# A four-layer graph network on one core: weights loaded by layer, one product taken out, and a new order of the work on four engines

## The edit

The 29 loads become four groups with a semaphore each; only the first group (4 loads) is issued ahead of the first period, and the others stand in periods 0, 1 and 2 of the same queue, behind that period's loads of x and adj. The making of the folded weights is cut into pieces that stand in periods 0 to 3 of TensorE, VectorE and ScalarE; the filter's logarithm there needs two more table loads on ScalarE. The product that counts each node's neighbours (adj by a column of ones) is gone, and with it the second column of the reciprocal; the check on nodes without neighbours now reads the sum of the softmax alone. On VectorE, the steps of each chain (sum, statistics, variance, ...) are separate calls, placed between the tiles and other chains. On TensorE and ScalarE the order of the calls changes. On GpSimd the mask is made between the two steps of the inverse deviation.

The diff, cut to its core (the pieces left out are the bodies of the other weight steps, moved as they were, and VectorE's helpers split into single steps):

```diff
-        weights = [(ident[:, :], ident_in), (heads[:, :], heads_in), (w0x[:, 0:F], W0), (w1x[:, 0:F], W1),
-                   (raw[:, 0, :], W_l), (raw[:, 1, :], W_r), (win[:, :], w_in2f), (w1f[:, :], fw1),
...
-        LOADS = len(weights)
+        weights0 = [(ident[:, :], ident_in), (w0x[:, 0:F], W0),
+                    (vec[:, 0:1], a0.rearrange("(f k) -> f k", k=1)[0:F]),
+                    (vec[:, 1:2], a0.rearrange("(f k) -> f k", k=1)[F:2 * F])]
+        weights1 = [(w1x[:, 0:F], W1),
+                    (vec[:, 2:3], a1.rearrange("(f k) -> f k", k=1)[0:F]),
+                    (vec[:, 3:4], a1.rearrange("(f k) -> f k", k=1)[F:2 * F])]
+        weights2 = [(vec[FH * h:FH * (h + 1), 7:8], w_attn.rearrange("(f k) -> f k", k=1)) for h in range(H)]
+        weights2 += [(raw[:, 0, :], W_l), (raw[:, 1, :], W_r), (heads[:, :], heads_in)]
+        weights3 = [(radial[:, 0:1], widths.rearrange("(f k) -> f k", k=1)),
+                    (radial[:, 1:2], offsets.rearrange("(f k) -> f k", k=1)),
...
-            for to, source in weights:
-                sp.dma_start(to, source).then_inc(s_w, 16)
-
-
-            for k in range(4):
-                sp.sem_inc(s_store[k], 16)
...
+                if u == 0:
+                    load(weights1, s_w1)
+                if u == 1:
+                    load(weights2, s_w2)
+                if u == 2:
+                    load(weights3, s_w3)
+
+            load(weights0, s_w0)
+            for k in range(4):
+                sp.sem_inc(s_store[k], 16)
...
-            pe.wait_ge(s_w, 16 * LOADS)
...
+            def turn_weights0():
+                pe.wait_ge(s_w0, 16 * len(weights0))
+                nc.tensor.transpose(T[:, 0:F], w0x[:, 0:F], ident[:, :]).then_inc(s_wT, 1)
...
+            def turn_weights2(u):
+                if u != 1:
+                    return
+                pe.wait_ge(s_ws1, 1)
+                pe.wait_ge(s_scl, 1)
+                nc.tensor.transpose(T[:, 0:F], raw[:, 4, :], ident[:, :])
+                nc.tensor.transpose(T[:, F:2 * F], raw[:, 5, :], ident[:, :])
+                nc.tensor.transpose(T[:, 2 * F:3 * F], raw[:, 1, :], ident[:, :]).then_inc(s_wlr, 1)
...
-                mm(X0[:, 0:F + 1], prob0[:, a.slot2, :], h0[:, a.slot2, 0:F + 1], start=True, stop=True)
-                mm(X0[:, F + 1:F + 2], adj_a[:, a.offset % ADJ_RING, :], ones[:, 0:1], start=True, stop=True)\
+                mm(X0[:, 0:F + 1], prob0[:, a.slot2, :], h0[:, a.slot2, 0:F + 1], start=True, stop=True)\
...
             def period(u):
                 transpose_probs(at(u, 5), 1)
+                filter_values(u)
+                columns0(u)
+                turn12(u)
                 pair_sums(u - 1, 7)
+                project12(u)
                 finish_scores(at(u, 4), 0)
-                turn12(u)
-                near3(at(u, 7))
+                out1_matrices(u)
                 project0(at(u, 0))
-                project12(u)
                 attend2(at(u, 5))
                 pair_sums(u, 0)
                 pair_sums(u, 1)
                 turn_back2(at(u, 5))
+                turn_weights2(u)
+                turn_weights1(u)
+                near3(at(u, 7))
+                attend0(at(u, 0))
                 pair_sums(u, 2)
-                attend0(at(u, 0))
+                row_factors(at(u, 1))
                 pair_sums(u, 3)
-                row_factors(at(u, 1))
                 finish_scores(at(u, 4), 1)
+                filter_hidden(u)
                 transpose_probs(at(u, 4), 0)
+                columns1(u)
                 pair_sums(u, 4)
                 attend1(at(u, 1))
+                pair_sums(u, 5)
                 turn0(at(u, -1))
-                pair_sums(u, 5)
                 pair_sums(u, 6)
-
+                output_row(u)
+
+            turn_weights0()
...
-            nc.scalar.preload_act_table_set("natural_log_exp_and_others")
-            act.wait_ge(s_w, 16 * LOADS)
...
+            def filter_softplus(u):
+                if u != 2:
+                    return
+                act.wait_ge(s_hidb, 1)
+                nc.scalar.preload_act_table_set("natural_log_exp_and_others")
+                A(filt[:, 2:4], filt[:, 0:2], ACT.Abs).then_inc(s_soft, 1)
+                act.wait_ge(s_soft, 1)
+                A(filt[:, 2:4], filt[:, 2:4], ACT.Exp, scale=-1.0).then_inc(s_soft, 1)
+                act.wait_ge(s_soft, 2)
+                A(filt[:, 4:6], filt[:, 2:4], ACT.Ln, bias=1.0).then_inc(s_soft, 1)
+                nc.scalar.preload_act_table_set("exp_and_others")
...
             def period(u):
+                relu_mix1(at(u, 2))
+                filter_radial(u)
                 copy_turned0(at(u, 0))
-                relu_mix1(at(u, 2))
+                copy_turned12(u)
+                tiles(u, 0)
+                tiles(u, 1)
                 copy_probs(at(u, 5), 1)
-                tiles(u, 0)
-                copy_turned12(u)
-                tiles(u, 1)
-                scores0(at(u, 0))
                 copy_projected(u)
+                copy_h0(at(u, 0))
+                tiles(u, 2)
+                tanh_scores0(at(u, 0))
                 copy_attended2(at(u, 5))
-                tiles(u, 2)
+                exp_scores0(at(u, 0))
                 tiles(u, 3)
                 factors1(at(u, 1))
+                tiles(u, 4)
+                relu_attended2(at(u, 5))
+                copy_near3(at(u, 7))
                 exps(at(u, 4), 0)
-                copy_near3(at(u, 7))
-                relu_attended2(at(u, 5))
-                tiles(u, 4)
                 tiles(u, 5)
+                tiles(u, 6)
                 copy_probs(at(u, 4), 0)
-                tiles(u, 6)
                 copy_nbr1(at(u, 1))
                 exps(at(u, 4), 1)
                 tiles(u, 7)
+                filter_softplus(u)
...
+            def weights0_ready():
+                dve.wait_ge(s_wT, 1)
+                V.tensor_copy(raw[:, 2, :], T[:, 0:F]).then_inc(s_wTC, 1)
+                dve.wait_ge(s_wa, 1)
+                V.tensor_copy(wcol[:, 0:2], T[:, 256:258]).then_inc(s_own, 1)
+                dve.wait_ge(s_own, 1)
+                V.tensor_copy(w0x[:, F:F + 1], wcol[:, 1:2])
+                V.tensor_copy(src0[:, :], bcast(wcol[:, 0:1], [F, N])).then_inc(s_ws0, 1)
...
+            def recip0(a):
+                if not a.there():
+                    return
+                wait(dve, s_at0, a.count(plus=1))
+                V.reciprocal(recip_all[:, a.columns(1)], X0[:, 0:1]).then_inc(s_rs0, 1)
             def add0(a):
                 if not a.there():
                     return
-                u = a.offset
-                wait(dve, s_at0, a.count(plus=1))
-                V.reciprocal(recip_all[:, u, :], X0[:, 0:2 * F + 2].rearrange("p (k f) -> p k f", k=2)[:, :, 0])\
-                    .then_inc(s_rs0, 1)
                 wait(dve, s_rs0, a.count(plus=1))
-                V.scalar_tensor_tensor(sum0(a), X0[:, 1:F + 1], recip_all[:, u, 0:1], xin[:, a.slot4, :],
+                V.scalar_tensor_tensor(sum0(a), X0[:, 1:F + 1], recip_all[:, a.columns(1)], xin[:, a.slot4, :],
                                        ALU.mult, ALU.add).then_inc(s_sm0, 1)
...
             def period(u):
-                variance(at(u, 6), 16, u, 2, s_st2, s_ag2)
+                leaky1(at(u, 2))
+                filter_scaled(u)
+                tiles(u, 0)
                 check_adj(at(u, 0))
-                add1(at(u, 2))
-                tiles(u, 0)
+                variance2(at(u, 6), u)
                 tiles(u, 1)
                 tiles(u, 2)
+                add1(at(u, 2))
                 tiles(u, 3)
-                exponents1(at(u, 1), at(u, LAG))
+                max1(at(u, 1), at(u, LAG))
                 most(at(u, 4), 0)
-                variance(at(u, 2), 8, u, 1, s_st1, s_ag1)
+                exponents1(at(u, 1))
                 tiles(u, 4)
+                recip0(at(u, 0))
                 tiles(u, 5)
                 add0(at(u, 0))
+                leaky2(at(u, 5))
+                stats0(at(u, 0))
+                tiles(u, 6)
+                stats1(at(u, 2))
                 weights1(at(u, 1))
-                tiles(u, 6)
+                filter_exponents(u)
+                variance0(at(u, 0), u)
+                variance1(at(u, 2), u)
+                filter_bias(u)
+                weights1_ready(u)
                 most(at(u, 4), 1)
+                out1_kept(u)
+                output_row_kept(u)
+                weights2_scaled(u)
+                normed2(at(u, 5))
                 tiles(u, 7)
+                recip1(at(u, 1))
                 add2(at(u, 5))
                 mixed1(at(u, 1))
                 normed_three(u)
-
+                score_matrices(u)
+                stats2(at(u, 5))
+                weights2_ready(u)
+
+            weights0_ready()
...
+                shifted_three(u)
+                mask(at(u, LAG))
                 rstd_three(u)
-                mask(at(u, LAG))
```

(207 more changed lines are left out.)

207 lines of the change are left out of this document (75 added, 132 removed).

## The program it belongs to

```python
# x, adj: 64 graphs of 128 nodes and 128 features; adj is 0 or 1
def layer0(x, adj, W, a):
    h = x @ W
    alpha = tanh((h @ a[:f])[:, :, None] + (h @ a[f:])[:, None, :])
    attn = softmax(where(adj > 0, alpha, -1e15))
    su = sum(adj, axis=1)[:, :, None]
    return where(su == 0, x, attn @ h)
def layer1(x, adj, W, a):
    h = x @ W
    alpha = softmax(leaky_relu(s_i[:, :, None] + s_j[:, None, :], 0.2))
    return leaky_relu(alpha @ h + adj @ h, 0.2)
def layer2(x, adj, W_l, W_r, w_attn):          # 8 heads of 16 features
    g_sum = g_r[:, :, None] + g_l[:, None]     # every pair of nodes
    e = einsum('bijhf,f->bijh', leaky_relu(g_sum, 0.2), w_attn)
    a = softmax(where(adj == 0, -inf, e), axis=2)
    return leaky_relu(einsum('bijh,bjhf->bihf', a, g_r), 0.2)
def layer3(x, adj, ...):                       # radial filter of the distance
    W = (ssp(f_ij @ fw1 + fb1) @ fw2 + fb2) * rcut
    return ssp(einsum('bjf,bijf->bif', x @ w_in2f, W) @ ow1 + ob1) @ ow2 + ob2
for layer in (layer0, layer1, layer2, layer3):
    x = layernorm(x + layer(x, adj))
```

## Where the time went without the edit

| | |
|---|---|
| median of 3 runs | 1163.26 us (1163.24 to 1164.57) |
| the profiled execution's own time | 1164.27 us |
| its span | 1162.5 us, 25961 instructions |
| PE (TensorE matmul) busy | 1100.3 us, 95% of the span |
| DVE (VectorE) busy | 1061.9 us, 91% |
| ACT (ScalarE) busy | 1046.2 us, 90% |
| POOL (GpSimd) busy | 1000.7 us, 86% |
| chain of work that ended last | PE 87%, ACT 4%, DVE 1%, POOL 1% |
| from 110 to 1095 us (985 us) | PE 978.39, DVE 947.02, ACT 934.48, POOL 905.95 us busy |
| from 0 to 60 us | PE 24.99 us busy, DVE 21.11 |

### One profiled run, no edit

One profiled execution on the slowest core, in us unless ns is written; L12 is line 12 of the kernel. 1 busy time (PEld: TensorE's weight loads), 2 busy tenths in 40 slices (PEclk: granted clock), 3 DMA queues, 4 the chain that ended last, 5 costly groups with the idle time before them and its releaser, 6 DMA issues.

```text
span 1162.5 us, 25961 instructions
## 1 busy us (share of the span) xinstructions
PE 1100.3 (95%) x8602; PEld 527.8 (45%) x8602; DVE 1061.9 (91%) x2433; ACT 1046.2 (90%) x2809; POOL 1000.7 (86%) x834
## 2 busy tenths in 40 slices
PE   2689999999999999999999999999999999999795
PEld 1434444444444444444444444444444444443253
DVE  3389999999999999999999999999999999998486
ACT  1389999999999999999999999999999999999598
POOL 0199999999999999999999999999999999999565
PEclk9999999999999999999999999999999999999897
DMA  1000000000000000000000000000000000000013
GB/s 39 12 10 11 6 11 11 11 11 6 11 10 11 10 6 10 12 10 10 5 11 11 10 10 6 10 11 10 11 6 11 11 11 8 2 2 1 1 47 100
DMA packets 29808, 14.87 MB, mean 13 GB/s; under 512 B 3927, under 2 KB 29676, under 8 KB 29676
## 3 DMA queue, kind: packets, MB, share of 16 engines
q1 hardware_dynamic: 29676, 13.20, 3.9%
HBM read 9.00 MB, written 4.19 MB: 11 GB/s over the span
## 4 chain that ended last, share of the span: by engine, by line
PE 87%; ACT 4%; issue 1%; DVE 1%; POOL 1%; ACTq 0%; POOLq 0%; DVEq 0%
PE bank L992 40%; PE bank L1003 10%; PE bank L1106 6%; PE bank L1019 6%; PE bank L1006 2%; PE bank L1056 2%; PE bank L1087 2%; PE bank L1115 2%; PE bank L1068 2%; ACT Z L423 1%; PE bank L1080 1%; PE bank L1096 1%; PE bank L1070 1%; PE bank L1069 1%; PE bank L1072 1%
## 5 line engine op out<-in xcount | busy, mean ns | idle before, releaser
L1595 POOL TENSOR_TENSOR Z<-gl,gx 128x896 f32<-128x896 f32 x512 | 848.3, 1683 | 67.9 <-ACT gl L1240 55.9
L1417 DVE TENSOR_TENSOR Z<-bank,gx 128x1024 f32<-128x1024 f32 x512 | 598.2, 1210 | 0.4 <-ACT gl L1240 0.4
L992 PE MATMUL bank<-Z,ssum 128*32 128x512 f32 x4096 | 518.6, 601 | 3.7 <-issue 3.1
L1182 ACT ACTIVATE Z<-Z 128x896 f32<-128x896 f32 x512 | 506.9, 990 | 3.6 <-POOL Z L1595 3.5
L1180 ACT ACTIVATE Z<-gl,gr 128x128 f32<-128x128 f32 x512 | 227.0, 443 | 0.0
L992 PEld LDWEIGHTS bank<-Z,ssum 128*32 128x32 f32 x4096 | 103.5, 111 | 140.9 <-issue 113.1
L1191 ACT ACTIVATE prob<-bank,negmax 128x128 f32<-128x128 f32 x512 | 148.9, 400 | 0.0
L1003 PE MATMUL bank<-gl,slin 128*128 128x512 f32 x256 | 137.9, 620 | 0.0
L1426 DVE TENSOR_REDUCE negmax<-bank 128x4 f32<-128x512 f32 x128 | 87.2, 681 | 7.7 <-PE bank L1006 7.7
L1200 ACT ACTIVATE pT<-bank 128x512 f32<-128x512 f32 x128 | 83.7, 654 | 2.9 <-PE bank L1019 2.9
L1019 PE MATMUL bank<-ident,prob 128*128 128x128 f32 x512 | 80.7, 280 | 1.8 <-ACT prob L1191 1.7
(11 more groups left out here) (187 smaller groups left out, 1683.1 us busy)
## 6 DMA issues: line engine op xcount, KB each, us to landing
xin<-x_dram SPq DMA_DIRECT2D x64, 64.0 KB, 2.0
adj_a<-adj_dram SPq DMA_DIRECT2D x64, 64.0 KB, 1.8
out_dram<-Z SPq DMA_DIRECT2D x16, 256.0 KB, 2.3
vec<-L_gnn_w_attn_dram SPq DMA_DIRECT2D x8, 0.1 KB
ident<-ident_dram SPq DMA_DIRECT2D x1, 64.0 KB
w0x<-L_gnn_W_dram SPq DMA_DIRECT2D x1, 64.0 KB
w1x<-L_gnn_W_dram SPq DMA_DIRECT2D x1, 64.0 KB
raw<-L_gnn_W_l_dram SPq DMA_DIRECT2D x1, 64.0 KB
```

What stands on the lines that cost most here:

```text
L992: last = mm(E[half][32 * c:32 * c + 32, :], ssum[:, t, :], Z[:, half, t, c::4, :], start=(t == 0), stop=False, skip_group_check=True)
L1182: A(Z[:, half, t, last:TILES, :], Z[:, half, t, last:TILES, :], ACT.Relu).then_inc(s_za, 1)
L1417: V.tensor_tensor(Z[:, half, t, 0:count, :], bcast(GL[g.slot2][:, 0:N].rearrange("p (a j) -> p a j", a=1), [F, count, N]), bcast(minus_gr, ...
L1595: G.tensor_tensor(Z[:, half, t, first:TILES, :], bcast(gl[:, g.slot2:g.slot2 + 1, :], [F, TILES - first, N]), bcast(minus_gr, [F, TILES - ...
```

## Timing with the edit

The kernel now needs 0.67% less time.

The change made the kernel faster, by about a third of what was forecast: 1156.08 us (1155.15 to 1156.38, 4 runs) against 1163.58 us (1163.24 to 1164.57, 4 runs), a ratio of 0.9933 with a 95% interval of 0.9916 to 0.9950. The forecast was 1142 us, in a range that ended at 1156 us.

The account below looks back on a forecast made before the run. The prediction took TensorE, almost never idle, to bound the 16.11 us period, paid about 61 times after a start paid once. Its terms summed as 1163.3 - 14 (start) - 7 (middle) = 1142 us, range 1127 to 1156 us.

Parts of the forecast that it names:

- The start: Before the first graph's transposition: it begins some 23 us earlier, near 6 us; 9 us given back, 14 us gained.
- One reason that was named: VectorE in period 1 waits for a group of loads that is issued late; part of the 9 us given back.
- two more table loads on ScalarE: Weight steps in periods 0 to 3: ScalarE loads two tables more; part of the 9 us given back.
- The count product: TensorE, each middle period: without this product, 0.2 to 0.25 us less.
- The separate sums: TensorE, each middle period: taking pair sums 5 and 6 apart costs about 0.2 us.
- VectorE's split chains: Each middle period: they relieve nearly full VectorE and let TensorE wait less for the last tiles, 0.1 us.
- The sum of the middle: Net of the middle's terms: about 0.1 us less a period, times 61 periods 6 to 7 us.
- The way to a slower kernel: Middle: TensorE waits for tiles or ScalarE's copies; 0.4 us a period costs 24 us, ending at 1173 us; slower 0.08.
- The last phase and the drain: End of the kernel, after the middle periods: they stay as they are.

## Afterwards

### Why the prediction was right in its direction and wrong in its size

The main cause of the measured outcome: the change wins 13.8 us once, at the start, and loses 0.13 us on average in each of 57 periods of the middle, because it puts the two transpositions of the next graph between two pair sums of TensorE that followed each other before. That costs 0.29 us a period, more than the removed product and all other moves give. With those transpositions ahead of both sums again, and nothing else different, the changed kernel took 1140.04 instead of 1156.08 us; the kernel before, with them between the sums, took 1180.86 us instead of the 1163.92 us that it took beside it. The forecast had the sign of the middle wrong: it took too much for the removed product, too little for the separate sums, and counted a wait of TensorE for VectorE that wasn't there.

- The start, forecast as 23 us earlier with 9 us given back, so 14 us. The size held: the end of period 0 comes 23.95 us earlier, and 10.15 us of it are given back, so that the lead is 15.02 us in period 3 and 13.80 us in period 6. Most of it is the order of the loads: with all of them issued first again the changed kernel took 1167.85 us. Periods 1 to 3 are longer, as forecast: from one milestone (a GpSimd step that stands once in each period) to the next 10.8, 11.0 and 16.6 us, against 7.0, 8.1 and 14.4 us. The chain of work that ended last runs through weight steps there, through VectorE's score matrices from 24.41 us (1.17 and 1.07 us) and from a table load at 35.11 us to a filter product at 37.62 us; how much of the 10 us they make was not tried alone. One reason that was named did not happen: VectorE did not wait for the late loads. Up to 60 us the trace puts no idle time of VectorE down to a load, and with all loads issued first those periods were as long or longer. Another was counted double: two more table loads on ScalarE were forecast, and it is one, as the kernel before has one at 27.54 us where the kernel after has two. Each load takes 1.28 us. The Trainium skill, "ScalarE: Activation LUTs", section "What ACT_TABLE_LOAD costs", states 1283 ns for the load, which this trace bears out, and a drain of about 1380 ns with each switch, which it doesn't: the next instruction starts at 36.41 us, 0.02 us behind the end of the load at 36.39 us, and the load itself 0.01 us behind the instruction before it.
- The count product, forecast as 0.2 to 0.25 us less in each period. This term was about twice too large: with that product put back alone the period grew by 0.12 us and the kernel by 8.8 us, to 1164.91 us. The product itself holds TensorE for 0.21 us, but with it in place it stands between layer 0's attention product and the pair sums; without it the attention product, then directly ahead of the sums, takes 0.32 instead of 0.22 us.
- The separate sums, forecast as 0.2 us more. They cost 0.29 us: two sums in a row take 1.85 us from start to start, two apart 2.00 us, and the two groups of other products at their borders lengthen by 0.10 and 0.04 us. The forecast took only the sums' own lengths out of the timeline (2 x 1.07 - 1.92 = 0.22 us), and not what the border, at which products of 128 columns of weights follow sums of 32 or go ahead of them, does to the products beside it. The Trainium skill, "TensorEngine Tiling (Array Packing)", section "Key Properties", states that a change of the tiling mode drains the engine. The trace agrees as far as it goes: the sums are products of 128 rows by 32 columns in the array, and where a product of 128 by 128 follows, a group takes 1.00 instead of 0.85 us; that the drain is this gap was not shown separately.
- VectorE's split chains, forecast as 0.1 us less of TensorE's waiting. This step failed. With VectorE's old order put back alone the changed kernel took 1156.35 us, against 1156.08 us, and its period stayed at 16.24 us. TensorE was not waiting for VectorE, so the relief, 2.5 us in each 50, bought nothing. Only with the two sums together again did it count: 1140.04 us with the new order, 1147.78 us with the old, in which TensorE reads a tile 0.06 us after VectorE has made it.
- The sum of the middle: forecast -0.1 us a period, measured +0.13. The measured terms are -0.12 (count product) and +0.29 (the separate group), and -0.04 is left for all other moves on the four engines, which were not tried singly. TensorE's own timeline shows that they nearly cancel: the two projections of layer 0 take 0.60 instead of 0.45 us and the row factors, now alone between two sums, 0.26 instead of 0.16 us; against that the projections of layers 1 and 2 take 1.22 instead of 1.28 us, the transposition back 0.27 instead of 0.37 us, and layer 0's attention product, which no longer stands directly behind sums, about 0.1 us less (an estimate from the 0.32 us there and the 0.22 us elsewhere). Times 57 periods, the error of 0.23 us is 13 us, and the time missed the forecast by 14 us.
- The way to a slower kernel, that TensorE would wait more for tiles and copies, was not what happened. In 40 periods of the middle the distance from the start of one of TensorE's groups to the next is the same within 0.02 us from period to period, in the kernel before and in the kernel after: its own stream sets the pace, and the change made that stream longer.
- The last phase and the drain were forecast as unchanged; the six periods from milestone 63 to 69, in which no new graph enters, came out 2.05 us shorter together, and 0.5 us of that is lost again behind them. What shortened them was not tried.

### What to carry to other kernels

An engine that never idles is made faster only by a shorter stream of its own: price a reordering there by the starts of its instructions across the borders between unlike products, since a separate group costs the engine at both of its ends. Removing an instruction next to such a border gives back less than its length, because its neighbour takes over the price. Relief for an engine beside the limit is worth nothing until the limit moves, and then may be worth a good deal; so try it together with what moves the limit.

### What was not expected of the hardware

A group of pair sums (eight instructions of 128 x 32 weights) took 0.85 us from start to start when another group of sums followed, and 1.00 us when a product with 128 columns of weights followed; a product of 128 to 130 columns of data (two instructions) took 0.22 us in a run of its kind, 0.32 us directly ahead of sums and 0.32 us directly behind them. The busy time of TensorE showed none of this: its rows overlap, and it read 50.00 of 50 us with a period of 15.95, 16.11, 16.24 and 16.38 us alike. A table load on ScalarE took 1.28 us with no further gap around it.
